# Two VectorE operations of an attention kernel in other forms: the normalised queries and the 16 carried maxima

## What was changed

The operation for the normalised queries takes its mean as the per-partition scalar and its reciprocal deviation as a second tensor, broadcast along the row. The 16 carried maxima are written as the maximum of `max_head` with itself.

```diff
@@ queries(b)
-                    nc.vector.tensor_scalar(qf[:, :], x_in[:, :], mv1[:, 0:1], rstd1[:, 0:1], ALU.subtract,
-                                            ALU.mult).then_inc(q_done, 1)
+                    nc.vector.scalar_tensor_tensor(out=qf[:, :], in0=x_in[:, :], scalar=mv1[:, 0:1],
+                                                   in1=rstd1[:, 0:1].to_broadcast([P, M]), op0=ALU.subtract,
+                                                   op1=ALU.mult).then_inc(q_done, 1)
@@ step(it)
-                            nc.vector.tensor_copy(maxes[:, 0:LEAD * NCH], max_head[:, :]).then_inc(head_copied, 1)
+                            nc.vector.tensor_tensor(maxes[:, 0:LEAD * NCH], max_head[:, :], max_head[:, :],
+                                                    ALU.max).then_inc(head_copied, 1)
```

## What the kernel has to compute

```python
x = x + xattn(layernorm(x), ctx, ctx)
# per batch and head: softmax(q^T k / 4) over 512 keys, times v
x = x + ffn(layernorm(x), w_router, w_fc, w_proj)
# the better of 2 experts per row, hidden 2048,
# square(where(h >= 0, h, 0.5 * h)), times its weight
```

## The kernel as it stood

| | before |
|---|---|
| median of 3 runs | 1827.93 us (1826.87 to 1829.94) |
| span of the profiled execution | 1827.6 us |
| TensorE busy | 1708.8 us (94%) |
| VectorE busy | 1180.8 us (65%) |
| ScalarE busy | 1008.7 us (55%) |
| GpSimd busy | 437.4 us (24%) |
| chain that ended last | PE 69%, DMA 12%, SPq 9%, issue 4%, DVE 2% |

### Its profile

The page is one execution under the profiler, slowest core; times in us unless marked ns, Lnnn a source line. Parts: engine busy times, 40 slices in busy tenths (PEclk is TensorE's granted clock), DMA queues, the critical chain, the costliest instruction groups (busy, mean ns, idle before and its releaser), DMA issues.

```text
span 1827.6 us, 39032 instructions
## 1 busy us (share of the span) xinstructions
PE 1708.8 (94%) x8920; PEld 995.3 (54%) x8921; DVE 1180.8 (65%) x2340; ACT 1008.7 (55%) x1938; POOL 437.4 (24%) x814
## 2 busy tenths in 40 slices
PE   3999999999999999999966999999998999999997
PEld 0333333333333333333325888888887888888885
DVE  7999998999999999998822434343443434344342
ACT  1687887878877877787762333333332333333332
POOL 2244444444444444444230000000000000000000
PEclk9899999999999999999997999999999999999999
DMA  7668677686786786776756211111115412122121
GB/s 122 114 139 163 147 148 146 142 155 151 143 166 138 148 166 137 150 161 141 195 173 249 103 46 46 35 46 37 44 46 213 177 60 69 52 63 69 52 69 35
DMA packets 179556, 212.81 MB, mean 116 GB/s; under 512 B 17408, under 2 KB 132096, under 8 KB 177984
## 3 DMA queue, kind: packets, MB, share of 16 engines
q1 hardware_dynamic: 174240, 195.23, 45.9%
q0 software_dynamic: 5280, 17.11, 2.8%
HBM read 102.11 MB, written 59.57 MB: 88 GB/s over the span
## 4 chain that ended last, share of the span: by engine, by line
PE 69%; DMA 12%; SPq 9%; issue 4%; DVE 2%; ACT 2%; POOL 1%; POOLq 0%; DVEq 0%; ACTq 0%
PE v_bank L864 21%; PE o_bank L913 20%; DMA qst<-qparts 8%; PE v_bank L743 7%; PE o_bank L771 7%; PE a_bank L757 7%; SPq L330 4%; PE a_bank L732 4%; SPq L343 3%; PE v_bank L732 3%; DMA sorted_rows<-row,slot 2%; DMA x_res<-in_x 1%; ACT probs L605 1%; DVE max_head L962 1%; SPq L336 0%
## 5 line engine op out<-in xcount | busy, mean ns | idle before, releaser
L605 ACT ACTIVATE probs<-a_bank 128x512 f32<-128x512 f32 x1024 | 533.4, 604 | 139.8 <-PE a_bank L757 138.9
L743 PE MATMUL v_bank<-kst,qst 96*128 (+1 forms) x1024 | 400.0, 394 | 63.9 <-DMA qst<-qparts 38.1
L913 PE MATMUL o_bank<-down_sb,act_t 128*128 x1584 | 412.0, 402 | 2.1 <-issue 2.1
L864 PE MATMUL v_bank<-up_sb,f_lnt 128*128 x1584 | 402.0, 403 | 4.1 <-issue 2.2
L757 PE MATMUL a_bank<-qst,kst 98*128 (+1 forms) x1024 | 391.8, 386 | 4.0 <-ACT probs L605 3.7
L864 PEld LDWEIGHTS v_bank<-up_sb,f_lnt 128*128 128x128 f32 x1584 | 294.0, 190 | 74.9 <-issue 9.3
L962 DVE TENSOR_REDUCE maxes<-v_bank 128x1 f32<-128x512 f32 x512 | 325.0, 676 | 2.5 <-PE v_bank L743 2.3
L962 DVE TENSOR_REDUCE max_head<-v_bank 128x1 f32<-128x512 f32 x512 | 318.7, 677 | 8.1 <-PE v_bank L743 7.7
L913 PEld LDWEIGHTS o_bank<-down_sb,act_t 128*128 128x128 f32 x1584 | 288.0, 188 | 63.0 <-issue 3.0
L771 PE MATMUL o_bank<-probs,vt 128*32 128x512 f32 x2048 | 275.5, 610 | 0.0
L1093 DVE TENSOR_TENSOR leaky<-v_bank,half_h 128x512 f32<-128x512 f32 x132 | 91.4, 692 | 253.7 <-ACT half_h L706 253.7
(11 more groups left out here) (99 smaller groups left out, 1368.4 us busy)
## 6 DMA issues: line engine op xcount, KB each, us to landing
kst<-kparts SPq DMA_DIRECT2D x192, 128.0 KB
qst<-qparts SPq DMA_DIRECT2D x192, 128.0 KB, 6.7
rows_in<-sorted_rows SPq DMA_DIRECT2D x66, 258.0 KB, 2.7
down_sb<-down_t SPq DMA_DIRECT2D x8, 2048.0 KB, 13.6
partial<-y_out SPq DMA_DIRECT2D x33, 256.0 KB, 2.9
part_in<-partial SPq DMA_DIRECT2D x33, 256.0 KB, 3.3
c_in<-in_ctx SPq DMA_DIRECT2D x32, 256.0 KB, 5.3
x_in<-in_x SPq DMA_DIRECT2D x32, 256.0 KB
```

Source lines behind the costliest of these rows:

```text
L605: nc.scalar.activation(probs[:, q % 4, hh, :], a_slot(it, s, hh)[0][:, :], ACT.Exp, scale=SCALE).then_inc(a_read, 1)
L743: nc.tensor.matmul(bank[:, :], qst[0:KR, b % RING, h, j * P:(j + 1) * P], kst[0:KR, b % RING, h, :], start=True, stop=True).then_inc(v_fil ...
L864: last = nc.tensor.matmul(h_bank[hs % 2][:, :], f_lnt[:, a, k, :], up_sb[:, expert, w, k, hs * 512:(hs + 1) * 512], start=(k == 0 and (a, ...
L913: last = nc.tensor.matmul(y_bank[:, :], act_t[:, a, k, :], down_sb[:, place, w, k, :], start=(k == 0 and (a, w) == PRODUCTS[0]), stop=(k = ...
```

## Expected

Loops through transfers, with waits at L1030 and for stacked queries, were taken to bound it, not VectorE alone: 0.7 plus 0.2 us, 0.9 times 32 is 29 us, less about 2 at the ends, giving 1801 us (1779 to 1823).

## Timing with the edit

About level: a run takes 0.42% more time than it did.

| | before | after |
|---|---|---|
| median of 20 runs each | 1822.7 us | 1831.42 us |
| ratio to before, 95% interval | | 1.0042 (1.0026 to 1.0057) |
| span of the profiled execution | 1827.6 us | 1828.5 us |

The kernel became slower by 0.42%, which is 7.7 us of 1822.7; the two medians lie 8.7 us apart. The two profiled executions differ by only 0.9 us, since runs of the same kernel spread over more than 10 us (before: 1816.36 to 1829.94). So the traces tell what an operation does, and the ratio of all the runs tells what it costs.

The account below looks back on a forecast made before the run.

Parts of the forecast that it names:

- the saving of 0.93 us on the queries: Attention part, VectorE, once per batch: the new form of the queries takes 0.74 us instead of 1676 ns.
- The copy: VectorE's copy of 16 maxima, once per batch shortly before L1030: 866 ns falls to some 0.17 us, 0.70 us less.
- The share that reaches the end: Part of the VectorE savings that shortens the kernel: 0.7 of 0.93 us for the queries, 0.2 of 0.70 for the copy.
- the wait ahead of the residual sum: VectorE at L1030, mostly for the indirect store of previous rows: 46.2 us, almost all its idle time between 100 and 900 us.
- The way to a slower kernel: VectorE waits longer at L1030, TensorE runs dry, matmuls slow: 0.87 us lost in ten more batches, 1837 us; chance of slower 0.06.
- the feed-forward part is untouched: The part of the kernel outside attention: the change was claimed to leave it as it was.

## Looking back

### Why the prediction missed

The forecast was 27 us less, at 1801 us. The measured ratio is 1.0042 (1.0026 to 1.0057), slower.

**The step that failed first** was the saving of 0.93 us on the queries. In place of it, their mean rose by 0.07 us, from 1676 to 1744 ns. The duration of the new form was taken from another operation with a scalar and a second tensor, at 742 ns for as many elements, and set against the queries' mean of 1676 ns, as if 1676 ns were the work of the old form. It was mostly a wait. Without a GpSimd operation beside it the old form takes 0.53 us and the new one 0.73 us. In nearly all batches (29 of 32 before, 28 after) GpSimd's subtraction `w_lo`, some 1.3 us long, is running or about to start when VectorE comes to the queries. They end at a fixed distance behind its end: 0.28 us in the old form, 0.55 us in the new one. The Trainium skill's page "SBUF — State Buffer", section "SBUF: two separate sides", says that VectorE and GpSimd share one pair of SBUF ports as an exclusive lock. An operation of VectorE takes part in it, the same section says, when it runs in a two-port mode, or when it has two SBUF inputs against a GpSimd operation that reads SBUF. This case's traces agree for both forms: the change only went from one kind to the other, and the wait stayed.

**The main cause of the slowdown** is those 0.27 us per batch by which the new form of the queries holds VectorE longer behind the end of `w_lo`. Times the 28 batches in which it waits for `w_lo` they are 7.6 us by the trace, against 7.7 us by the ratio. VectorE comes later to the next row maximum, and TensorE, which needs the bank that this maximum reads, waits for it: 28 times and 8.6 us in all between 100 and 900 us, against once and 0.2 us before. The sum of TensorE's waits in that stretch, 38.0 us before and 38.8 after, does not show the loss in this pair of executions, since the waits for the stacked queries (17.8 us before) are gone; the runs do. The cause was isolated: with the queries alone in the new form the ratio was 1.0052 (1.0029 to 1.0074), and with the kernel before and a harmless 0.28 us of VectorE work right behind the queries it was 1.0048 (1.0025 to 1.0071), and in both TensorE waited for the maxima 28 times, 8.6 us in all. The same work right ahead of the queries, where it falls into the wait, gave 0.9989 (0.9966 to 1.0012), and 1.1 us of such waits. Why it is 0.27 us, where alone the two-tensor form is only 0.20 us longer, no run separates: behind the wait either form takes less than alone (0.28 against 0.53 us, 0.55 against 0.73 us). The Trainium skill's page "VectorE: DVE Perf Modes", section "Mode 2×_2P — use both read ports for one tensor", says that an fp32 operation with one tensor in SBUF runs at two elements per cycle and one with two tensors does not. The distances of 0.28 and 0.55 us for the same 512 elements, a factor of two, agree.

**The copy** was to fall from 0.87 to 0.17 us. The new form took 0.86 us, since both forms end 0.03 us behind the end of GpSimd's operation L566. The straight line through larger operations was right for the operation itself, which took 0.17 us in one batch near the start of both kernels, where it began 0.04 us before L566. In the steady batches the operation is not what the duration measures. With the maxima alone in the new form the ratio was 1.0003 (0.9982 to 1.0023).

**The share that reaches the end.** The prediction counted 0.7 of the 0.93 us on the queries as time that the kernel gains. That step was optimistic too. With the queries one stage earlier, away from `w_lo`, the old form took 0.54 us instead of 1.68, and the kernel had a ratio of 1.0018 (0.9996 to 1.0040). Of 31.9 us that VectorE won, 25.7 us came back as longer waits, 17.8 of them for TensorE (5.5 ahead of the maxima and 12.3 ahead of the reciprocals). This compares profiled executions 10.8 us apart; beside one that is as fast (1815.1 us, with only the form of the maxima changed) all of the 30.4 us won came back. The move changed the order in stage 4 as well, so this is one placement and not a bound. VectorE later at this place costs in full (7.7 us for 7.6 us); VectorE earlier waits for TensorE. The prediction's reading that almost all of VectorE's idle time was the wait ahead of the residual sum was also strong: it was 46.2 of 59 us.

**The way to a slower kernel** that the prediction named was a longer wait ahead of the residual sum, with TensorE running dry behind it and ten more batches with slow matmuls. Its first part came: that wait grew from 46.2 to 55.3 us, and TensorE waited for the residual sum 25 times, 27.3 us in all, against 17 times and 18.2 us. Its price did not carry the result. Six groups of eight products ran slow against four before, and TensorE's busy time rose by only 2.9 us (1708.8 to 1711.7). With the queries alone in the new form there was one such slow group, and with the filler behind the queries there were two, and both kernels were as slow as the changed one, within the intervals. That the longer wait follows from the later queries was not tested by itself; it was 54.1 and 51.3 us in those two kernels.

What was right: the feed-forward part is untouched (from 905 to 1827 us TensorE was busy for 875.6 us before and 876.4 after), and the change acts on two operations once per batch.

### What to carry to other kernels

Before an operation is replaced because its mean is long for its size, look at single instances, above all one with nothing beside it, and see whether its end is tied to the end of an operation on another engine. If it is, the duration contains a wait, and what counts is what lies behind the end of the wait: here 0.27 us there cost 0.4 to 0.5% of the kernel, and the same time ahead of it was free. Between two forms that both wait, take the one that streams faster.

### What the runs showed of the hardware

- A VectorE operation on SBUF data counts as busy while it waits for a GpSimd operation: the queries, 0.53 us alone, were recorded with 1.80 us, and the copy of 16 elements with 0.87 us against 0.17 us.
- When VectorE had issued its operation while GpSimd ran one and had a further one at hand, both GpSimd operations came first: in the kernel before, the queries began at 360.33 us during `vt` (360.21 to 360.60), `w_lo` began at 360.58, and VectorE ended 0.28 us behind it.
- The two-tensor form waits for GpSimd just as the one-tensor form does: in 28 batches it ended 0.54 to 0.56 us behind the end of `w_lo`. A reduction from PSUM does not. In the kernel before, a maximum that began at 412.30 us, inside a `w_lo` from 412.16 to 413.50 us, took the usual 0.68 us.
- What follows the wait is shorter than the operation alone: 0.28 against 0.53 us, and 0.55 against 0.73 us.
- GpSimd is held in the same way when VectorE comes first. In the changed kernel the queries that began at 74.98 us took their bare 0.73 us, and GpSimd's cast of 32x128 elements, which began at 74.99 us, took 0.87 us against its usual 0.28.
